# Causal attention with a lagged second pass: value products split into two column halves, maxima products issued in pairs, the sums' copy one step later

## The diff under test

`pv` gets a `side`. Side 0 (columns 0 to 255 of the chunk) is issued at the end of the step after its scores, as all 512 columns were; side 1 (columns 256 to 511) is issued one step later, behind the first pair of maxima products. The first step of a chunk still has all 512 columns at side 0. Blocks whose columns begin at 256 or 384 have no side 0. Since a chunk's last sums are now complete one step later, ScalarE's copy of them moves from the end of the next chunk's first step to the start of its second. The third and fourth maxima products stand together ahead of the second two scores, instead of ahead of and behind them, and the second two scores take the row halves in the order (0, 1).

```diff
-    HALVES = (0, 1), (1, 0)
+    HALVES = (0, 1), (0, 1)
+    MID = CH // 2
...
-        def before_at(j, mxg, old):
-
-            return (mxg, j - LAG - 1) if j > LAG else (old, NS + j - LAG - 1)
+        def before_at(j, mxg, old, far):
+
+            return (mxg, j - LAG - far) if j >= LAG + far else (old, NS + j - LAG - far)
...
-            def pv(eg, e):
+            def pv(eg, e, side):
+
                 c, n = ESTEPS[e]
-                if e == HEADS_AT[c] and not (first and e == 0 and eg is mxg):
+                r0 = (n - CT * c) * P if n >= CT * c else 0
+                if e == HEADS_AT[c]:
+                    lo, hi = (0, CH) if side == 0 else (CH, CH)
+                else:
+                    lo, hi = (r0, MID) if side == 0 else (max(r0, MID), CH)
+                if side == 0 and e == HEADS_AT[c] and not (first and e == 0 and eg is mxg):
                     pe.wait_ge(o_ready, 1)
                     pe.sem_inc(o_ready, -1)
-                r0 = (n - CT * c) * P if n >= CT * c else 0
+                if lo >= hi:
+                    return
                 for h in range(GH):
-                    mm = pe.matmul(OV[32 * h:32 * h + 32, r0:], Vg[:, eg[1], n, h], Pr[:, e % 2, h, r0:],
-                                   start=(e == HEADS_AT[c]), stop=(e == ENDS[c]), tile_position=(0, 32 * h),
+                    mm = pe.matmul(OV[32 * h:32 * h + 32, lo:hi], Vg[:, eg[1], n, h], Pr[:, e % 2, h, lo:hi],
+                                   start=(e == HEADS_AT[c]), stop=(e == (ENDS[c] - 2, ENDS[c])[side]), tile_position=(0, 32 * h),
                                    skip_group_check=True)
-                if e == ENDS[c]:
+                if side == 1 and e == ENDS[c]:
                     mm.then_inc(ov_done, 1)
...
                 if mxg is not None:
                     for half in range(2):
                         maxima(*MSTEPS[j], 0, half)
+                bg, b = before_at(j, mxg, old, 2)
+                if bg is not None and b < NS:
+                    pv(bg, b, 1)
                 if eg is not None:
...
                     scores_t(eg, e, 0)
                 if mxg is not None:
-                    maxima(*MSTEPS[j], 1, 0)
+                    for half in range(2):
+                        maxima(*MSTEPS[j], 1, half)
                 if eg is not None:
                     scores_t(eg, e, 1)
-                if mxg is not None:
-                    maxima(*MSTEPS[j], 1, 1)
-                eg, e = before_at(j, mxg, old)
-                if eg is not None:
-                    if mxg is None and e == NS - 1:
+                bg, b = before_at(j, mxg, old, 1)
+                if bg is not None and b < NS:
+                    if mxg is None and b == NS - 1:
                         pe.wait_ge(p_ready, GH)
                         pe.sem_inc(p_ready, -GH)
-                    pv(eg, e)
+                    pv(bg, b, 0)
...
             for e, (c, n) in enumerate(ESTEPS):
                 r0 = (n - CT * c) * P if n >= CT * c else 0
+                if e == HEADS_AT[c] + 1 and not (first and e == 1):
+                    act_out(act, (c + 1) % NC)
...
                         act.activation(Pr[:, e % 2, 2 * half + p, r0:], ST[:, 2 * p + half, r0:], ACT.Exp).then_inc(p_ready, 1)
-                        if e == HEADS_AT[c] and (p, half) == (1, 1) and not (first and e == 0):
-                            act_out(act, (c + 1) % NC)
```

## The program it belongs to

```python
q = proj(wq, bq)
k = proj(wk, bk)
v = proj(wv, bv)
scale = 1.0 / np.sqrt(HD).astype(np.float32)
scores = jnp.einsum('bhqd,bhkd->bhqk', q, k) * scale
mask = jnp.triu(jnp.full((t, t), NEG, jnp.float32), k=1)
attn = jax.nn.softmax(scores + mask, axis=-1)
out = jnp.einsum('bhqk,bhkd->bhqd', attn, v)
out = out.transpose(0, 2, 1, 3).reshape(b, t, d)
return out @ wo + bo
```

## The kernel as it stood

| | |
|---|---|
| time, median of 3 (lowest, highest) | 2641.72 us (2639.54, 2643.72) |
| the profiled execution: time, span | 2642.56 us, 2640.8 us |
| mean granted TensorE clock | 0.933 |
| TensorE, VectorE, ScalarE busy | 2264.9, 1669.6, 1360.7 us |
| `pv`, line 1387 | 2560 products, 303.9 us busy |
| `maxima`, line 1350, products of 512 columns | 1280 in the group, 375.2 us busy |

### One profiled run, no edit

One profiled execution on the slowest core, in us unless ns is written; L12 is line 12 of the kernel. 1 busy time (PEld: TensorE's weight loads), 2 busy tenths in 40 slices (PEclk: granted clock), 3 DMA queues, 4 the chain that ended last, 5 costly groups with the idle time before them and its releaser, 6 DMA issues. The chain is left out here.

```text
span 2640.8 us, 45266 instructions
## 1 busy us (share of the span) xinstructions
PE 2264.9 (86%) x13293; PEld 1203.8 (46%) x13293; DVE 1669.6 (63%) x4089; ACT 1360.7 (52%) x2999; POOL 250.9 (10%) x422
## 2 busy tenths in 40 slices
PE   4569999898999968999999999999974788888768
PEld 2235555664665641333333333333343455555545
DVE  5788887635334348888888888889456344463323
ACT  2345555433234320766657666666755455555545
POOL 1011110000000001000000000000034000007201
PEclk7889999999999985999999999999986899999889
DMA  3000000020010123111111101100001000000010
GB/s 105 8 24 17 16 9 9 8 72 21 0 48 25 48 72 79 41 38 26 28 36 28 38 19 34 29 24 2 2 33 33 1 9 9 8 17 26 17 33 9
DMA packets 81981, 72.62 MB, mean 27 GB/s; under 512 B 21222, under 2 KB 79135, under 8 KB 81734
## 3 DMA queue, kind: packets, MB, share of 16 engines
q1 hardware_dynamic: 75782, 65.93, 8.5%
q0 software_dynamic: 3648, 2.15, 0.4%
q10 hardware_dynamic: 2304, 1.58, 0.2%
HBM read 50.05 MB, written 25.79 MB: 29 GB/s over the span
## 5 line engine op out<-in xcount | busy, mean ns | idle before, releaser
L1465 ACT ACTIVATE att_Pr<-att_ST 128x512 f32<-128x512 f32 (+3 forms) x1280 | 587.0, 542 | 282.1 <-ACTq L1464 268.7
L1480 DVE TENSOR_REDUCE att_mx<-att_MX 128x1 f32<-128x512 f32 x768 | 474.4, 682 | 25.7 <-DVEq L1476 24.5
L1350 PE MATMUL att_MX<-att_K,att_Q 48*128 48x512 bf16 (+3 forms) x1280 | 375.2, 362 | 49.3 <-PEq L1349 45.7
L1367 PE MATMUL att_ST<-att_Q,att_K 51*128 51x512 bf16 (+7 forms) x2560 | 396.2, 349 | 12.9 <-PEq L1365 10.9
L1387 PE MATMUL att_OV<-att_Pr,att_Vg 128*32 128x512 f32 (+3 forms) x2560 | 303.9, 547 | 0.1
L1481 DVE CUSTOM_DVE_ANT_0 att_MX<-att_MX,att_above 128x384 f32<-128x384 f32 (+3 forms) x512 | 238.2, 520 | 60.8 <-DVEq L1476 53.6
L1350 PEld LDWEIGHTS att_MX<-att_K,att_Q 48*128 48x128 bf16 x1280 | 99.7, 94 | 366.7 <-issue 345.8
L1367 PEld LDWEIGHTS att_ST<-att_Q,att_K 51*128 51x128 bf16 (+1 forms) x2560 | 149.9, 94 | 107.2 <-issue 54.6
L509 PE MATMUL mix_pF<-mix_xm,cmw_Wfk 128*128 128x512 f32 x256 | 121.0, 624 | 20.1 <-DVE mix_xm L744 10.2
L954 PE MATMUL fq_pF<-fq_fT,fq_w1T 128*128 128x512 f32 x256 | 112.3, 593 | 3.1 <-issue 1.6
L527 PE MATMUL mix_pO<-cmw_Wfv,mix_kf 128*128 128x256 f32 x512 | 112.1, 380 | 2.5 <-ACT mix_sg L580 2.5
(11 more groups left out here) (342 smaller groups left out, 3542.8 us busy)
## 6 DMA issues: line engine op xcount, KB each, us to landing
qk_pieces<-fq_piece SPq DMA_DIRECT2D x48, 256.0 KB, 3.0
att_Q<-qk_pieces SPq DMA_DIRECT2D x384, 32.0 KB, 1.8
att_K<-qk_pieces SPq DMA_DIRECT2D x336, 32.0 KB, 1.8
mix_xin<-in_x SPq DMA_DIRECT2D x8, 512.0 KB, 3.8
mix_xres<-in_x SPq DMA_DIRECT2D x8, 512.0 KB
out<-x SPq DMA_DIRECT2D x8, 512.0 KB, 2.9
hT<-in_w SPq DMA_DIRECT2D x2, 1024.0 KB, 7.5
mod_wmod<-in_L_wmod SPq DMA_DIRECT2D x1, 1536.0 KB
```

Source lines behind the costliest of these rows:

```text
L1350: pe.matmul(MX[:, u[0] % 3, 0:cols], Q[k, 0, mxg[1], c, p, rr * P:(rr + 1) * P], K[k, 0, mxg[1], w, p, 0:cols], start=True, stop=True).the ...
L1367: mm = pe.matmul(ST[:, 2 * p + half, r0:], K[k, part, eg[1], n // CT, p, n % CT * P:(n % CT + 1) * P], Q[k, part, eg[1], c, p, r0:], start ...
L1465: act.activation(Pr[:, e % 2, 2 * half + p, r0:], ST[:, 2 * p + half, r0:], ACT.Exp).then_inc(p_ready, 1)
L1480: return dve.tensor_reduce(best, part, AX.X, ALU.max)
```

## Forecast, written ahead of the run

It took TensorE to bind, with one wait for a bank in each step. Seven overlapped groups were to add 4 us and the last stretch about 2, +6 in all, giving 2647 us, range 2617 to 2675.

## Timing with the edit

Slower: a run takes 1.5% more time than it did.

The changed kernel takes 2682.14 us (2678.08 to 2683.91) against 2641.27 us: a ratio of 1.0152, 95% interval 1.0134 to 1.0169, so 41 us slower. The forecast had said 2647 us, at most 2675.

What follows compares the result with a forecast made beforehand.

Steps and rivals of the forecast that it cites:

- slower the likeliest: Whole kernel: chance 0.47 that the change makes it slower, against 0.35 faster and 0.18 within 0.2%.
- the pairing itself takes no columns away: Maxima products on TensorE: pairing saves no columns, since single products already ran beside scores of the other row half.
- the fourth product's wait: Full step: the fourth maxima product waits about 0.28 us for its bank; the moved half hides most of it.
- the price of the second block: Value products on TensorE: splitting costs 0.14 us for two halves plus about 0.09 for a second entry, up to 0.23.
- the 0.05 us that a full step should gain: Full step: the wait hidden, less the split's price, leaves a gain of about 0.05 us.
- the sum had put 0.6 us more: Group of 40 steps: 28 split steps pay 6.4 us and about 5.8 us of waits come back.
- a quarter of the reductions' 2.48 us: First reduction of a step: begins at 1284.40, takes this long, so the fourth maxima product cannot start much before 1285.15.
- the 0.14 us between 0.57 + 0.57 and 1.00 us: Value products on TensorE: two blocks of 256 columns cost 1.14 us against 1.00 for one of 512.
- The copy of the sums one step later: ScalarE's later copy of a chunk's sums: counted as nothing.

## Review

### Why the kernel is slower and the prediction missed it

The change splits the value products of a step in two column halves and puts one of them behind the first pair of maxima products, and it puts the third and fourth maxima products together ahead of four scores. The kernel went from 2641.3 to 2682.1 us, ratio 1.0152 (1.0134 to 1.0169). The forecast was 2647 us, between 2617 and 2675, with slower the likeliest.

**The main cause is the pair.** With only the pair undone, so that the fourth maxima product stands behind the four scores again (and the row halves are in their old order), the changed kernel took 2648.8 us: 33 of the 41 us. The prediction gave the pair no price, since "the pairing itself takes no columns away: the single products already ran beside scores of the other row half". That is true of columns and is the step that failed, because it left out waiting. There are three banks for four maxima products, so the fourth always needs the bank that the step's first reduction frees. TensorE's products start in program order. Where the fourth stands behind the scores its wait has them in front of it; where it stands ahead of them, they wait too. The idle time before the maxima products does not show this: it rose from 49.3 to 67.8 us with the change, but was 67.6 us with the pair undone. The pair's cost is in the busy time of TensorE, 2300.2 us against 2269.4 with the pair undone, because products that start a little late still overlap the ones before them.

**A short wait costs more than its length.** In a full step of the changed kernel the fourth product starts only about 0.04 us behind the third. Yet from the third maxima product to the value products it takes 0.86 us, against 0.75 us with the pair undone. These are the rows of the profile:

```profile
1292.18 0.41 PE L1351 MATMUL att_MX<-att_K,att_Q 48*128 48x512 bf16 x2
1292.34 0.28 PEld L1368 LDWEIGHTS att_ST<-att_Q,att_K 51*128 51x128 bf16 x4
1292.40 0.71 PE L1368 MATMUL att_ST<-att_Q,att_K 51*128 51x512 bf16 x4
```

The weights of the four scores are loaded from 1292.34 on, 0.16 us after the third maxima product, and the four scores are 0.71 us long. When the first reduction was cut to 128 columns, which frees the bank in time, their loads began together with the pair (1242.69 for both) and the four took 0.60 us; the value products then followed the third maxima product by 0.74 us, with the pair as without it, and a full step took 2.65 us either way. So in full steps it is the wait that costs and not the order of the row halves: the wait holds back the weight loads behind it as well. The trace shows how. Each of the first two of the four scores has a wait of its own, for exponentials that had ended by 1291.76, and TensorE's queue took these waits one by one, 0.15 us apart. Behind the waiting product they come at 1292.26 and 1292.42 and the weight loads at 1292.34 and 1292.49, after the pair; with the bank free in time they had come at 1242.37 and 1242.52, before the pair's start at 1242.69, and cost nothing. The Trainium skill says in "PSUM — Partial Sum Buffer", section "Engine vs sequencer instructions", that weight loads can overlap running matmuls, but that matmuls start and complete in program order; this case agrees on both, with the loads at 1242.69 beside the pair, and with the scores behind a maxima product that had to wait longest (1320.99 after 1320.70, with pairs and no split).

**Steps with few columns pay more than full ones.** A full step is 0.09 us longer with the pair than without it (2.77 against 2.68). Of the 4.8 us between the two kernels in the second group of 40 steps, 2.5 lie in the 28 steps whose maxima products have 512 columns, 1.5 in the four with 128 columns and 0.7 in the four with 384. With the short reduction the gap between pair and no pair fell from 33.3 to 16.3 us. What stays lies mostly in the steps of 128 columns, where the fourth product waits even for the short reduction and starts 0.32 us behind the third (1251.01 after 1250.68).

**The wait without the split** shows the same cause at full size. With the pairs and the value products in one block at the end of the step the kernel took 2777.8 us; the fourth product started 0.71 us behind the third (1320.70 after 1319.99), with the second four scores behind it, and a full step took 3.19 us where the kernel before has 2.67. The split and its new place are what makes the pair bearable, by moving the third and fourth products later in the step.

**What the prediction had right.** It put the fourth product's wait at 0.28 us, of which most would be hidden by the new place of a half. With the split moved and no pair, third maxima product to value products fell from 1.01 to 0.75 us, by 0.26. It put the price of the second block at 0.23 us. In the same run the step was 2.68 us against 2.67 before, so about 0.27 us were paid for 0.26 us saved, and the 0.05 us that a full step should gain were not there. A group of 40 steps was 110.2 us against 110.1, where the sum had put 0.6 us more. So the forecast of about nothing for the split and its places came out, and the kernel's likeliest time was low by the pair's 33 us. One figure on the way does not follow from its rows: a quarter of the reductions' 2.48 us after the first one's start at 1284.40 is 1285.02 and not 1285.15. The 0.28 us were an estimate beside it, and the 0.26 us saved bear them out.

**Its reason for that price was half right.** It took the 0.14 us between 0.57 + 0.57 and 1.00 us as a cost of the second block. With both halves one behind the other at the old place the kernel took 2640.9 us, ratio 0.9998 (0.9988 to 1.0007), and the sixteen products 1.00 us. So the cost is paid where value products meet other products, and the changed kernel has two such places more in a step, one into and one out of the value products. That the types differ there, float32 and bf16, is not the reason on the way out: in the kernel before, a block of 512 columns held TensorE for 1.00 us both where bf16 products followed (1285.54 to 1286.54) and where float32 transposes did (1273.54 to 1274.54). Whether it is the step from value products, each in 32 columns of the array, to wider ones stays open, as does the reason on the way in.

**The other 8 us go with the clock.** With the split moved and no pair, four of the second to seventh groups are within 0.8 us of those before the change, and two are longer, the third (118.8 us against 113.6) and the fifth (119.7 against 113.2); the stretch from the eighth group's start to the last copy is 2.3 us shorter, and so is a little at the start. In the third group TensorE ran at a granted clock of 0.50, the lower of its two levels (1.2 GHz), for 13.7 us (start:end, length, busy us of TensorE, of its weight loads, of VectorE, ScalarE and GpSimd, granted clock, DMA share, GB/s):

```profile
1242.00:1265.70 23.70, 22.12 (x280) 10.08 (x279) 20.80 (x59) 14.20 (x35) 0.84 (x4) 1.00 0.16 40
1265.70:1279.40 13.70, 13.57 (x83) 4.38 (x76) 8.05 (x17) 5.62 (x13) 1.43 (x4) 0.50 0.21 58
```

The changed kernel has a spell of the same length in its longest group, the fifth (126.2 us against 113.2):

```profile
1490.00:1514.00 24.00, 22.63 (x262) 9.99 (x261) 18.81 (x55) 13.41 (x34) 0.83 (x4) 0.93 0.14 34
1514.00:1527.80 13.80, 13.67 (x82) 4.18 (x83) 8.11 (x13) 6.18 (x15) 1.43 (x4) 0.51 0.22 56
```

TensorE had been busy for 22.1 of the 23.7 us before the one spell and 22.6 of the 24.0 before the other, so no long idle stretch went ahead. Nothing that was run tells why the clock fell there. The kernel before was granted 1.00 from 1250 to 1275 us and from 1475 to 1500; over the whole stretch from 1060 to 1900 us it had 0.99, the kernel with the pair undone 0.97 and the changed one 0.98. The prediction had no term for it. That the 8 us are clock is read from the group lengths, and the ten executions with the pair undone point the same way: the one with the highest mean clock, 0.933 as in the kernel before, took 2642.9 us, and the slowest, with one of the two lowest clocks, 0.925, took 2656.6. No run holds the clock still, so it is not shown.

**The copy of the sums one step later** was given nothing in the forecast. The run with only the pair undone keeps it and has groups as long as before, so that holds, as far as it can be told apart from the split, since no run moves the copy alone.

### What to carry to other kernels

On an engine that takes its work in program order, an instruction that may have to wait for a buffer belongs behind everything that does not need it; gathering it with its like ahead of ready work gives its wait to all of that work, and to its weight loads. Do not look for the price in the idle time alone, which stayed at 67.8 and 67.6 us here while the kernel changed by 33 us. Before such a move, count the buffers against the products issued between two frees: here four products had three banks, and the fourth was the one that moved. And price a split by what stands on either side of each part, and not by the number of parts: the same two halves cost nothing side by side and 0.27 us a step apart.

### What the runs showed of the hardware

- A block of value products (eight float32 rows of the trace, of 512 columns) took 1.00 us, and so did sixteen of 256 one behind the other. Eight of 256 with bf16 products on both sides took 0.57 us, so two separate blocks took 0.14 us more than one. The block of 512 took 1.00 us with float32 transposes behind it too. The Trainium skill's "FP8 and Floating Point Precision", section "TensorE Precision Notes", has true float32 as four passes through the array; the rows agree in so far as 256 more columns of value products add 0.43 us, where bf16 products of 512 columns follow each other in the same rows after 0.22 us (1292.18 and 1292.40), so that a float32 column takes 3.9 times as long as a bf16 one.
- A maxima product that starts 0.04 us behind its mate, for want of a bank, made the four scores behind it 0.11 us longer (0.71 against 0.60 us), through their weight loads. The waits in TensorE's queue, those of the scores being fulfilled already, were taken 0.15 us apart (1292.11, 1292.26, 1292.42).
- Spells of 13.7 us at the lower clock (0.50 and 0.51 granted) came in the changed kernel and in the one with the pair undone, after over 20 us of a TensorE that was busy for 93 to 94%, and not in the kernel before. Their cause stays open.
